# A cross-attention and mixture-of-experts kernel: loads, norms, clips and logits in another order, and unread products on TensorE

**Profiler page.** The page is one execution under the profiler, slowest core; times in us unless marked ns, Lnnn a source line. Parts: engine busy times, 40 slices in busy tenths (PEclk is TensorE's granted clock), DMA queues, the critical chain, the costliest instruction groups (busy, mean ns, idle before and its releaser), DMA issues.

```text
span 172.6 us, 4063 instructions; the slowest of 8 cores (167.4 to 172.6 us)
## 1 busy us (share of the span) xinstructions
PE 140.7 (82%) x1676; PEld 91.3 (53%) x1676; DVE 85.2 (49%) x280; ACT 83.5 (48%) x139; POOL 10.3 (6%) x22
## 2 busy tenths in 40 slices
PE   0297789693999996869899699989799986939990
PEld 0175457453776664656567466746354443527760
DVE  2560671726523593465475117385355793468001
ACT  3015857835255875734748636464444626640000
POOL 2400300000000030000020000011000011000000
PEclk9999999998589999987999999999999997896999
DMA  5899999999904979976879100009999995000000
GB/s 47 252 306 270 375 324 361 253 303 335 307 34 103 263 240 265 300 253 153 330 154 407 78 4 2 0 9 293 327 297 341 326 387 221 0 0 4 0 4 23
DMA packets 7293, 34.30 MB, mean 199 GB/s; under 512 B 846, under 2 KB 3062, under 8 KB 5606
## 3 DMA queue, kind: packets, MB, share of 16 engines
q1 hardware_dynamic: 6838, 33.66, 61.6%
q10 hardware_dynamic: 432, 0.33, 0.9%
HBM read 33.93 MB, written 0.06 MB: 197 GB/s over the span
## 4 chain that ended last, share of the span: by engine, by line
PE 64%; DVE 14%; ACT 9%; issue 7%; DMA 1%; POOL 1%; POOLq 0%; DVEq 0%; ACTq 0%
PE PS L846 12%; PE PS L916 10%; PE PS L835 10%; PE PS L862 8%; PE PS L1089 6%; PE PS L879 6%; ACT p_sb L392 4%; PE PS L888 3%; DVE p_sb L613 2%; ACT room_h L367 2%; PE PS L998 2%; DMA x_sb<-in_x 1%; POOL rstd L294 1%; PE PS L937 1%; PE PS L1076 1%
## 5 line engine op out<-in xcount | busy, mean ns | idle before, releaser
L392 ACT ACTIVATE p_sb<-PS,sc_bias,sc_scale 125x896 f32<-125x896 f32 (+1 forms) x24 | 26.3, 1097 | 22.3 <-PE PS L862 22.2
L613 DVE TENSOR_SCALAR p_sb<-p_sb 125x896 f32<-125x896 f32 (+1 forms) x24 | 14.9, 625 | 40.2 <-ACT p_sb L392 40.2
L846 PE MATMUL PS<-wv_raw,ctx_tail 128*125 128x256 f32 (+1 forms) x96 | 27.0, 421 | 0.8 <-ACT room_h L367 0.7
L835 PE MATMUL PS<-ctx_tail,wk_raw 128*128 128x376 f32 x64 | 25.5, 526 | 0.5 <-ACT room_v L382 0.5
L916 PE MATMUL PS<-w_slots,ownT 128*64 128x384 f32 x112 | 22.0, 523 | 2.3 <-ACT neg L418 1.5
L846 PEld LDWEIGHTS PS<-wv_raw,ctx_tail 128*125 128x125 f32 (+1 forms) x96 | 18.0, 200 | 4.9 <-issue 1.3
L862 PE MATMUL PS<-q_bd,room_k 32*125 32x112 f32 (+1 forms) x384 | 17.4, 297 | 3.3 <-issue 1.9
L367 ACT ACTIVATE room_h<-room_h 128x1124 f32<-128x1124 f32 x16 | 18.2, 1137 | 0.0
L879 PEld LDWEIGHTS PS<-p_sb,room_v 125*32 125x32 f32 (+1 forms) x768 | 11.0, 109 | 12.7 <-issue 12.1
L879 PE MATMUL PS<-p_sb,room_v 125*32 125x56 f32 (+1 forms) x768 | 14.7, 216 | 3.0 <-issue 3.0
L835 PEld LDWEIGHTS PS<-ctx_tail,wk_raw 128*128 128x128 f32 x64 | 12.4, 205 | 7.2 <-issue 1.2
(11 more groups left out here) (134 smaller groups left out, 138.2 us busy)
## 6 DMA issues: line engine op xcount, KB each, us to landing
w_slots<-in_wgu SPq DMA_DIRECT2D x7, 1536.0 KB, 11.3
room_h<-in_ctx SPq DMA_DIRECT2D x8, 1124.0 KB, 8.1
w_slots<-in_wd SPq DMA_DIRECT2D x4, 1536.0 KB, 13.8
ctx_tail<-in_ctx SPq DMA_DIRECT2D x8, 376.0 KB, 7.9
room_h<-in_wgu SPq DMA_DIRECT2D x1, 1536.0 KB, 8.1
pack<-in_pack SPq DMA_DIRECT2D x1, 1424.5 KB, 18.6
x_sb<-in_x SPq DMA_DIRECT2D x1, 336.0 KB, 13.0
wqT<-in_wq ACTq DMA_DIRECT2D x1, 256.0 KB, 6.1
```

Source lines behind the costliest of these rows:

```text
L392: nc.scalar.activation(p_sb[0:r, n % 2].rearrange("p (g x) -> p g x", g=NG4), PS[0:r, S_BANK:S_BANK + GR, 0:KH * PAIR], ACT.Exp, bias=sc_b ...
L613: nc.vector.tensor_scalar(p, p, EXP_MIN, EXP_MAX, ALU.max, ALU.min).then_inc(s.p_ready, 1)
L835: ins = mm(PS[:, K_BANK[j], 0:TAIL], wk_raw[:, k, js], ctx_tail[:, w % TAILS, k, 0:TAIL], start=(k == 0), stop=(k == KH - 1))
L846: ins = mm(PS[0:rows[c], K_BANK[half], c % 2 * H:(c % 2 + 1) * H], ctx_tail[:, w % TAILS, k, keys], wv_raw[:, k], start=(k == 0), stop=(k ...
```

**Timings so far.**

| what | value |
|---|---|
| measured time, median of 3 (range) | 174.57 us (174.42 to 175.91) |
| profiled execution, its own time | 174.38 us |
| its span, slowest core (all cores) | 172.6 us (167.4 to 172.6) |
| busy PE / VectorE / ScalarE | 140.7 / 85.2 / 83.5 us |
| mean granted TensorE clock, slowest and fastest core | 0.948 / 0.978 |
| DMA, mean over the span; share in 8 to 32 us | 199 GB/s; 1.00 and over |
| granted clock 40 to 60, 146 to 152, 152 to 158 us | 0.83, 0.83, 0.73 |
| waits of PE on bank readers at L605 (a second one) and L627 (two) | 0.9, 0.8 and 0.8 us |
| VectorE waits for x_sb at 18.25 us | 5.33 us |

**Task.**

```python
def _L0_xattn_ref(...):                     # 16 heads of width 16
    ...
    scores = jnp.einsum('bhsd,bhtd->bhst', q, k) / scale
    scores = jnp.clip(scores, -50.0, 50.0)
    ...
    probs = jax.nn.softmax(scores, axis=-1)
    ...
    ctx = jnp.einsum('bhst,bhtd->bhsd', probs, v)
    ...
    delta = _nan_clean(ctx @ Wo.T + bo)
    delta = rs * delta
    ...                                     # normalised, times gamma, plus beta
    return delta

def _L0_ffn_ref(...):                       # 64 experts of width 96, room for CAP tokens in each
    router_logits = x @ gate_w
    topk_w, topk_ids = _grouped_topk(router_logits, bias)
    y = _routed_moe(x, topk_w, topk_ids, w_gate, w_up, w_down)
    shared = jax.nn.silu(x @ ws_gate) * (x @ ws_up) @ ws_down
    return (y + shared).reshape(orig_shape)

x = x + _L0_xattn_ref(_layernorm(x, axis=-1), ctx_2048, mask_BxS2_ik0, ...)
x = x + _L0_ffn_ref(_layernorm(x, axis=-1), ...)
```

**Change tried.** The tokens of the other batches are loaded ahead of the second tail and the first head of the context, and VectorE normalises them before its first clip. Their turns and queries move one to three steps up. ScalarE sums the second window's head earlier, and takes the exponential of the logits ahead of a head sum. In the token tiles, VectorE does `token_second` and the new `token_raw` ahead of the clip, and TensorE turns the tokens one step later. In the last window the logits go behind job 3. In the tail, jobs 3 and 4 are multiplied and turned later, job 5 earlier, and the last logits come ahead of job 7. A new `stay_awake` multiplies the identity by itself with nobody reading the result: 10 times in the opening, 4 times ahead of the last turn of tokens, 10 times ahead of the counts. GpSimd sets the ones of the values in another order.

```diff
+TURN_ORDER = (0, 1, 2, 5, 3, 4, 6, 7)
+HIDDEN_ORDER = {0: 1, 1: 1, 2: 1, 5: 2, 6: 3, 3: 4, 4: 4, 7: 5}
...
             sp.dma_start(wv_raw[:], wv_in).then_inc(wv_in_, 16)
+            sp.dma_start(x_sb[:, 1:NT], x_in[:, 1:NT]).then_inc(x_rest_in, 16)
+            load_tail(1)
             load_head(0)
-            load_tail(1)
-            sp.dma_start(x_sb[:, 1:NT], x_in[:, 1:NT]).then_inc(x_rest_in, 16)
             load_head(1)
...
         ScalarE, side(w, c)
+                        if not general and w == 0:
+                            turned(2, slice(TT, TOK), 0)
+                    if c == 1:
                         if tile is not None and odd:
                             tokens_turned(tile)
-                    if c == 1:
+                        if not general and w == 0:
+                            turned(3, slice(TT, TOK), 1)
                         if w == 0:
                             values_saved(0, 1)
                         if w + 1 < windows:
                             keys_saved(w + 1, 1)
-                            if not general and w > 0:
-                                sum_head(w + 1, 1)
+                        if tile is not None and odd:
+                            exp_logits(tile)
                         if not general and w == 0:
-                            turned(2, slice(TT, TOK), 0)
+                            sum_head(1, 0)
+                        if not general and 0 < w < windows - 1:
+                            sum_head(w + 1, 1)
...
         VectorE
-                def token_delta(t):
+                def token_raw(t):
                     dve.wait_ge(s.od_psum, t + 1)
                     nc.vector.tensor_tensor(raw[:], PS[0:TT, M_BANK, 0:H], bo_bc, ALU.add).then_inc(s.od_saved, 1)
+
+                def token_delta(t):
...
                     dve.wait_ge(x_rest_in, 16)
                     moments([x_sb[:, i] for i in range(1, NT)], 1)
+                    step(normalised([xn[:, i] for i in range(1, NT)], [x_sb[:, i] for i in range(1, NT)], 1, 2))
+                    clean_normalised(1, NT)
...
-                    if not general and w == 1 and c < 2:
-                        queries_saved(slice(c, c + 1), slice(TT, TOK), PS[:, M_BANK, 0:REST].unsqueeze(1), 2 + c)
-                    if not general and w == 1 and c == 2:
+                    if not general and w == 0 and c == 2:
+                        queries_saved(slice(0, 1), slice(TT, TOK), PS[:, M_BANK, 0:REST].unsqueeze(1), 2)
+                    if not general and w == 1 and c == 0:
+                        queries_saved(slice(1, 2), slice(TT, TOK), PS[:, M_BANK, 0:REST].unsqueeze(1), 3)
+                    if not general and w == 1 and c == 1:
                         dve.wait_ge(flag_psum, 1)
...
                         if u and t == 0 and c == 0:
                             attention_output(u - 1)
+                        if tile is not None and odd and c == 0:
+                            token_second(tile)
+                        if tile is not None and not odd and c == 1:
+                            token_raw(tile)
                         if n + 1 < CH * windows:
                             clip(n + 1)
...
                 hidden_early(slice(0, FIRST))
+                token_raw(last)
                 token_delta(last)
                 token_moments(last)
-                dve.wait_ge(s.silu_ready, 3)
-                hidden_early(slice(FIRST, EARLY))
                 token_first(last)
                 hidden_late(5)
                 token_second(last)
                 hidden_late(6)
+                dve.wait_ge(s.silu_ready, 3)
+                hidden_early(slice(FIRST, EARLY))
...
         TensorE
-                def turn_tokens(t):
+                def turn_tokens(t, awake=0):
+                    bank_next(s.xnT_ready, t + 1)
+                    stay_awake(awake)
                     pe.wait_ge(s.xn2_ready, t + 1)
-                    bank_next(s.xnT_ready, t + 1)
...
+                def stay_awake(times):
+                    for _ in range(times):
+                        mm(PS[:, M_BANK, 0:128], ident[:], ident[:], start=True, stop=True)
+
                 if not general:
                     pe.wait_ge(ident_ready, 1)
+                    stay_awake(10)
                     pe.wait_ge(xh_ready, 1)
...
                     if c == 0:
                         if w > 0:
                             project_values(w, 1)
-                        if not general and w == 1:
-                            query_rest(1)
                         if w + 1 < windows:
                             project_keys(w + 1, 0)
-                        if tile is not None and odd:
-                            turn_tokens(tile)
-                        elif tile is not None:
-                            project_output(tile)
-                    if c == 1:
-                        if w == 0:
-                            project_values(0, 1)
-                        if w + 1 < windows:
-                            project_keys(w + 1, 1)
                         if not general and w == 0:
                             turn_rest(0)
...
+                        if tile is not None and not odd:
+                            project_output(tile)
+                    if c == 1:
+                        if not general and w == 0:
+                            turn_rest(1)
                         if tile is not None and odd:
+                            turn_tokens(tile)
+                        if w == 0:
+                            project_values(0, 1)
+                        if w + 1 < windows:
+                            project_keys(w + 1, 1)
+                        if not general and w == 0:
+                            query_rest(0)
+                        if tile is not None and odd and w + 1 < windows:
                             pe.wait_ge(s.xnT_ready, tile + 1)
                             logits(tile)
                     if c == 2:
-                        if not general and w == 0:
-                            turn_rest(1)
                         if w + 1 < windows:
                             project_values(w + 1, 0)
                         if not general and w == 0:
-                            query_rest(0)
+                            query_rest(1)
...
                             gate_up(3, 0)
                             gate_up(3, 1)
+                            if tile is not None:
+                                pe.wait_ge(s.xnT_ready, tile + 1)
+                                logits(tile)
...
-                turn_tokens(last)
-                pe.wait_ge(s.hT_saved, FIRST)
+                turn_tokens(last, 4)
+                pe.wait_ge(s.hT_saved, 1)
+                turn_hidden(5)
+                pe.wait_ge(s.xnT_ready, NT)
+                logits(last)
+                gate_up(7, 0)
+                gate_up(7, 1)
+                pe.wait_ge(s.hT_saved, 3)
                 turn_hidden(3)
                 turn_hidden(4)
-                pe.wait_ge(s.h_ready, 3)
-                gate_up(7, 0)
-                pe.wait_ge(s.xnT_ready, NT)
-                logits(last)
-                gate_up(7, 1)
-                turn_hidden(5)
                 turn_hidden(6)
                 bank_next(s.weights_ready, 1)
+                stay_awake(10)
                 for t in range(NT):
```

More of the change, by code:

```diff
@@ L56 @@
 JOB_BANKS = ((7, 7), (7, 7), (7, 4), (4, 5), (4, 5), (0, 1), (2, 3), (0, 1))
-TURN_BANKS = (6, 4, 5, 6, 4, 5, 2, 0)
+TURN_BANKS = (6, 4, 5, 4, 5, 6, 2, 0)
+TURN_ORDER = (0, 1, 2, 5, 3, 4, 6, 7)
+HIDDEN_ORDER = {0: 1, 1: 1, 2: 1, 5: 2, 6: 3, 3: 4, 4: 4, 7: 5}
 WT_BANKS = (6, 7)
@@ L294, in inverse_roots, with set_ones, set_counts @@
                 nc.gpsimd.tensor_tensor(rstd[:, i0:i1], var_eps[:, i0:i1], neg_half[:, i0:i1], ALU.pow).then_inc(s.rstd_ready, 1)
[L296 to L300, removed]
+            def set_ones():
+                step(nc.gpsimd.memset(v_sb[:, :, :, :, HD:], DEN))
+            def set_counts(s):
+                nc.gpsimd.tensor_copy(v_sb[:, :, CH - 1, :, HD:], count.unsqueeze(2).unsqueeze(3).to_broadcast([128, 2, NH, VW - HD])
+                                      ).then_inc(s.v_ones, 1)
             s = main
@@ L306, in _ @@
                                     pattern=[[-1, 128]], channel_multiplier=1).then_inc(ident_ready, 1)
+            set_ones()
             step(nc.gpsimd.memset(ctx_tail[:, :, :, TAIL:], 0.0))
@@ L310, in _ @@
             inverse_roots(s, 0, 1, 1)
+            inverse_roots(s, 1, NT, 2)
             pool.wait_ge(early_done, 16)
-            set_ones(s)
-            inverse_roots(s, 1, NT, 2)
+            set_counts(s)
             for t in range(NT):
@@ L433, in silu_late @@
                     act.wait_ge(s.gu_psum, 2 * j + 2)
-                    after(act, s.h_ready, j - EARLY + 1 if j - EARLY > 1 else 0)
+                    after(act, s.h_ready, HIDDEN_ORDER[j - 2] if j - EARLY > 1 else 0)
```

(26 more changed lines are left out.)

**Outcome.** Run time went down by 7.8%.

The changed kernel took 0.922 of the time before (95% interval 0.913 to 0.931): against the median of 175.05 us that is 161.4 us, 13.7 us less. The times behind the ratio are 160.35, 161.49 and 162.43 us.

The account below looks back on a forecast made before the run. TensorE was taken to bound the kernel between its waits (140.7 of 172.6 us busy). Opening 5.4, middle 4 and tail 2 us summed to 11.4 us, so 163.2 us; 163.3 us was predicted, 80% between 160 and 168 us.

Parts of the forecast that it names:

- the windows: Middle of the kernel: TensorE's waits for the second norm, logits' exponential and raw shrink, some returning as clip waits; 4 us.
- the opening: Start through window 2: earlier turns and queries remove gap and bank waits, unread products may wake the clock; 5.4 us.
- the tail: After the windows: logits sooner, turns and first down products at higher clock, less the cost of unread products; 2 us.
- new waits of clips: Windows: some of the gain comes back as waits for clips, leaving 4 us counted.
- the 1.90 us ahead of window 2's scores: Opening: TensorE's 1.90 us standing after window 1's step goes once turns and queries come one to three steps earlier.
- The new wait: Opening: the second query waits for a save standing behind a clip; about 1 us lost.
- the norms would not delay the first clip: Opening: norms ahead of clips should cause no delay, as the tokens land some 5 us earlier.
- the first ten products: Start: unread products fill idle time; if they wake the clock, first key products give 0.7 us, counted half.
- earlier logits: Tail: the last logits come about 2.5 us sooner, ahead of job 7.
- the ten products: Tail, ahead of the counts: unread products cost about 2.1 us at full clock, taking back much of the gain.
- 1 us of clock: Tail: turns and first down products at a higher clock give about 1 us.
- The strongest way to the other side: Norms delay first clips, ten products at half clock cost 4 us, waits move elsewhere: 177 us; slower by over 1%: 0.02.

**Why the prediction was right on the time, and where its steps missed.**

**The main cause.** The windows' order carried the largest part of the gain. With only the hunks of windows 2 to 7 put into the kernel before (second norm and save of the raw projection ahead of the clip, tokens turned one step later, the logits' exponential ahead of a head sum, the last logits behind job 3), it took 0.960 of the time (0.951 to 0.969), 7.0 us less; with only the opening's order it took 0.977 (0.968 to 0.987), 4.0 us less. Both together, with the tail's order as before and the first ten unread products kept, took 0.932, against 0.922 for the whole change, which is 13.7 us. TensorE was the engine that set the end. Each window hunk took away a stretch in which it stood for another engine's small piece of work that was queued behind a large one; the opening's order kept it at full clock behind a gap that stayed.

**The time.** 163.3 us were forecast, with 160 to 168 us as the range, and 161.4 us by the ratio came. The forecast sum was a fall of 11.4 us, the measured one 13.7 us. That the time fell inside the range owes something to misses of opposite sign: the windows gave 3.0 us more than forecast, the opening 1.4 us and the tail 1.0 us less. The parts measured add up to less than the whole; the difference is within the intervals and was not traced.

**The windows: forecast 4 us, measured 7.0 us; the mechanism right, the size too small.** The waits for the second norm outside the tail (2.5 us), for the logits' exponential (1.5 us) and for the raw save (1.6 us) were summed to 5.6 us, and 1.6 us of that was taken off for new waits of clips: this term was mis-sized. None for a clip came. The one new wait was 0.53 us ahead of job 4, on every core, for ScalarE's save of job 3. On core 1 windows 3 to 6 and the last step of window 7 fell from 58.7 us to 52.2 us. The even windows show the raw save alone, as nothing else of the change acts there: window 6 fell from 14.64 to 13.82 us and stayed at 14.64 us in the kernel without that hunk. The last step of window 7 fell from 5.22 to 3.67 us; the kernel before had this in it (core 1):
```profile
119.30 0.41 PE L895 MATMUL PS<-ident,xn 112*128 112x112 f32 x2 [1.14 <-DVE xn L593]
```
The wait of 1.14 us is gone, and the turn of 0.41 us stands behind the last scores now and so counts in the tail. With it and the new wait of 0.53 us the tail got back about 0.9 us.

The second part of the miss was not in the forecast at all. In window 4 of the kernel before, TensorE stood for 1.8 to 2.6 us in the middle of its weighted values on cores 0, 4 and 5, where other cores show 0.4 us or nothing, and ran at the lower clock behind it; window 4 took 16.2 to 16.9 us there and 12.6 to 13.2 us elsewhere. Core 4:
```profile
72.34 0.29 PE L879 MATMUL PS<-p_sb,room_v 127*32 127x56 f32 x5
75.22 0.79 PE L879 MATMUL PS<-p_sb,room_v 127*32 127x56 f32 x27 [2.59 <-issue]
```
On the mean of the eight cores it is 1.7 us (14.3 us, against 12.65 us in the kernel with the window hunks but for the raw save and the exponential, where no core has it). None of the eight cores has it after the change (11.5 to 11.6 us), nor with the window hunks alone; with only the opening changed, five cores stood at the same product for 0.3 to 1.2 us. So it goes with the code of the windows as it was before. It did not set the slowest core of that execution alone: cores 2 and 7, without it, took 172.2 us, core 0 with it 172.6 us. On core 7, which had no such stop, the window hunks took 4.5 us out of windows 3 to the second step of 7 and 1.55 us out of the last step and gave about 0.9 us back in the tail; an estimate from these is 5.1 us for the waits, and with 1.7 us for the stop it comes near the 7.0 us measured. The cause of the stop was not tested, nor how often it comes.

The exponential of the logits shows the pattern best. The kernel before, core 1, in window 5 (start us, us, engine, line):
```profile
93.20 0.51 PE L901 MATMUL PS<-pack,xnT 128*112 128x64 f32 x4
...
93.87 1.13 ACT L367 ACTIVATE room_h<-room_h 128x1124 f32<-128x1124 f32 x1
...
94.99 0.21 ACT L418 ACTIVATE neg<-PS 112x64 f32<-112x64 f32 x1
...
95.26 1.51 PE L916 MATMUL PS<-w_slots,ownT 128*64 128x384 f32 x8 [1.55 <-ACT neg L418]
```
The changed kernel, core 1, the same place:
```profile
89.26 0.58 PE L914 MATMUL PS<-pack,xnT 128*112 128x64 f32 x4
89.87 0.22 ACT L423 ACTIVATE neg<-PS 112x64 f32<-112x64 f32 x1
89.99 1.13 ACT L372 ACTIVATE room_h<-room_h 128x1124 f32<-128x1124 f32 x1
...
90.15 1.51 PE L929 MATMUL PS<-w_slots,ownT 128*64 128x384 f32 x8 [0.31 <-ACT neg L423]
```
A piece of 0.2 us on ScalarE, the exponential that frees the bank, stood behind a sum of 1.13 us; with it ahead of the sum, TensorE waits 0.31 us instead of 1.55 us.

**The opening: forecast 5.4 us; its order measured 4.0 us alone; this is the step that failed.** It was said that with turns and queries earlier the 1.90 us ahead of window 2's scores go. They did not: every one of the eight cores still shows 1.85 us or more. The changed kernel, core 4, timeline of that place:
```profile
36.92 1.13 ACT L372 ACTIVATE room_h<-room_h 128x1124 f32<-128x1124 f32 x1
...
38.05 0.65 ACT L448 ACTIVATE q_bd<-qT,early 128x112 f32<-128x112 f32 x2
...
38.80 0.70 PE L874 MATMUL PS<-q_bd,room_k 32*125 32x112 f32 x16 [1.85 <-issue]
39.43 1.99 PE L858 MATMUL PS<-wv_raw,ctx_tail 128*125 128x256 f32 x8
```
The queries had been clean since 35.4 us; what ended last was ScalarE, which spreads them (`q_bd`) only behind a head sum of 1.13 us. "Issue" at that place stood for a wait whose releaser the profile didn't name. The last line is where the gain did come from: the value products behind the gap took 1.99 us, where the kernel before took 3.1 us or more for them on every core and 3.7 us on cores 0 and 1. The granted clock of that stretch, core 1 before and then after (window, busy PE, PEld, DVE, ACT, POOL, granted clock, DMA share, GB/s):
```profile
40.00:50.00 10.00, 7.31 (x102) 5.72 (x102) 5.13 (x14) 5.26 (x9) 0.00 (x0) 0.83 0.92 315
```
```profile
40.00:50.00 10.00, 8.15 (x130) 5.99 (x126) 4.71 (x13) 6.59 (x11) 0.00 (x0) 1.00 1.01 315
```
Before, two bank waits of 1.0 and 0.9 us stood ahead of the same gap; after, they were gone (the wait for the query save is 0.5 us), and six of eight cores kept the full clock through it (the value products took 2.83 us on core 5 and 3.13 us on core 0, which did not). Over the five kernels with the new opening, 31 of 40 cores took 1.99 us for these products; over the three with the old one, none of 24 took less than 3.0 us. So the opening's order is what gave the 1.8 us of clock back; that it did so by the two waits is what the rows suggest, but no run took them out alone, and core 0 of the changed kernel lost the clock without them. The Trainium skill, in TensorE: Matmul & The Clock Gate, Part 1, says that "the default state is throttled, and activity releases the throttle"; the trace agrees in so far as the clock fell behind stretches in which TensorE stood.

The new wait was forecast at 1 us for the second query and was 0.5 us there, but the larger one, 1.4 us, was another: the second turn waits for the copy of the first, which stands behind both halves of a head sum on ScalarE. The first window took 10.5 us before and 11.9 us after on most cores, and 11.9 us with the opening's order alone; the next two gained more than that.

**The start: the load order took back about half of what the unread products gave.** It was said that the norms would not delay the first clip. On cores 3 to 6 they did, by 0.9 to 1.6 us (core 4: exponential done at 15.54 us, norms at 16.67 us, clip from 16.59 us), but it cost nothing: the first weighted values began 3.5 us behind the start of the first exponential on all eight cores, held back or not. What did cost is that the other tokens now load beside the first tail, and TensorE waits for that tail, for 1.3 us at most without the unread products and 2.0 us with them, where it was 0.3 us at most with the old order. Changed kernel, core 1 and then core 4, its first key products:
```profile
9.88 5.35 PE L847 MATMUL PS<-ctx_tail,wk_raw 128*128 128x376 f32 x8 [1.82 <-DMA ctx_tail<-in_ctx]
```
```profile
9.18 2.77 PE L847 MATMUL PS<-ctx_tail,wk_raw 128*128 128x376 f32 x8 [0.73 <-DMA ctx_tail<-in_ctx]
```
Behind the longer wait the same eight records take 5.35 us instead of 2.77 us, at a granted clock of 0.57 in 8 to 16 us where core 4 has 1.00. The first exponential began at 14.4 to 18.1 us after the change and at 15.9 to 17.5 us before. Over the kernels with the new load order it began at 16.4 us on the mean with the first ten products (three kernels) and at 17.3 us without (two), so the ten gave about 0.9 us where 0.35 us was forecast (a rough figure, as the three lie at 16.0 to 17.1 us); over those with the old order at 16.8 us, so the load order cost about 0.5 us.

**The tail: forecast 2 us, measured 1.0 us.** The terms named (2.5 us for earlier logits, 2.1 us lost to the ten products, 1 us of clock) add up to 1.4 us and not to 2, and the four products had no term. Measured on the mean tail, the order gave 2.0 us, the four products ahead of the last turn of tokens 1.6 us, and the ten ahead of the counts took 2.6 us. The forecast had the ten cost about 2.1 us and give back about 1 us by a higher clock. They cost 2.3 us (the counts' last product begins at 137.63 us on core 3 after, where VectorE had the pick some 2.3 us earlier), and gave nothing: with the ten alone taken out, the turns behind them took 1.15 us and the down products 10.58 us, the same as with the ten, the tail was 2.6 us shorter on the mean (0.4 us of that are the slow down products of two cores, told below), and the kernel took 159.12 and 160.93 us, about 1.4 us less than with the ten. The lower clock that the kernel before showed in that place had another source: without any unread product, but with the new order, the turns also take 1.15 us. What the four did is the opposite case: without them job 7's two halves took 4.47 us, with them 2.80 us.

**The strongest way to the other side** (177 us, the first clips held back, the ten products at half clock) did not happen: the first clips were held back on four cores but at no cost, and the ten ran at full clock (20 records in 2.40 us).

**What to carry to other kernels.**

Where one engine sets the end, look at what stands ahead of each of its waits on the other engine's queue: a bank save or norm of 0.2 to 0.4 us that is queued behind a clip or sum of 0.6 to 1.1 us can cost the whole larger piece (1.55 us became 0.31 us here), and moving such pieces ahead brought one new wait of 0.5 us. Before counting a gap as gone, find the last engine that releases it, above all where the profile says "issue"; here the queries came earlier and the spread behind a sum held the gap open. Unread products paid here where the engine stood anyway and had a job directly behind (four of them gave 1.7 us), and were pure cost where they were put on the chain itself (ten cost 2.3 us). When parts of a change pull both ways, each is taken out alone: taken out together, all 24 products showed about nothing, and leaving out only the ten gave a kernel about 1.4 us faster than the changed one.

**What the runs showed of the hardware that was not expected.**

- A stop of TensorE in the middle of a run of 32 products, on three of eight cores of one execution of the kernel before (1.8, 2.6 and 2.3 us) and 0.4 us or nothing on the others. On core 4 it lasted from 72.63 to 75.22 us, and the trace has one packet of 16,384 bytes of the instruction queue, begun at 72.62 us. The cores that hardly stood have such a packet too, between 70 and 74 us. The Trainium skill, in Runtime: NRT & Kernel Launch, Instruction fetch mechanics, says that crossing a block of 16 KiB is mostly hidden; if that packet is the cause, which no run here tested, it was not hidden on these cores.
- The down products ran at half clock for some microseconds on cores 1 and 6 of the changed kernel (12.26 and 12.23 us instead of 10.58 us) although TensorE had not stood there. The changed kernel, core 1:
```profile
144.00:146.00 2.00, 1.96 (x13) 1.11 (x13) 1.64 (x2) 0.08 (x1) 0.00 (x0) 0.87 0.00 0
146.00:148.00 2.00, 2.00 (x12) 1.30 (x10) 1.91 (x3) 0.00 (x0) 0.00 (x0) 0.50 0.00 0
148.00:150.00 2.00, 2.00 (x17) 1.39 (x15) 0.00 (x0) 0.00 (x0) 0.00 (x0) 0.78 0.00 0
```
The last idle time ahead of it was the 1.30 us before the turns of the weights (from 142.4 us on core 1). The other six cores had the same idle time and kept the full clock.
- With all eight cores busy for 19.3 to 19.9 of every 20 us from 60 to 120 us, the granted clock of the changed kernel was 1.00 on every core. The Trainium skill, in TensorE: Matmul & The Clock Gate, Part 1, has the clock limited to 13/16 once three cores of a die run dense products; in this execution that was not so.
